# Top-32 attention: the second head's exponentials move ahead of the transpose copies in even units

## The diff under test

In the even units from 2 to 14, ScalarE's list of work has the same entries in another order. The shift and the first half of the exponentials of head x = 1 stand ahead of the copies of transposed pieces 4 and 5, and the second half stands ahead of the last two score copies and of the copies of pieces 6 and 7. Nothing else differs.

```diff
@@ -763,11 +763,11 @@
                         fetch(w + 1, range(2, 4))
                         turned(g, range(2, 4))
                         fetch(w + 1, range(4, 6))
+                        exponentials(w, 1, [0])
                         turned(g, range(4, 6))
-                        exponentials(w, 1, [0])
+                        exponentials(w, 1, [1])
                         fetch(w + 1, range(6, SC))
                         turned(g, range(6, TU))
-                        exponentials(w, 1, [1])
                 turned(GROUPS - 1, range(TU))
                 gathered(GROUPS - 1)
                 context_turned(GROUPS - 1)
```

## The computation

```python
scores = jnp.einsum('bthd,bghd->bhtg', Q, K) / np.sqrt(DH)      # b 4, h 4, t 256, g 4096, d 32
scores = jnp.where(vision_mask[:, None, None, :], scores, -jnp.inf)
topv, topi = jax.lax.top_k(scores, K_TOP)                       # K_TOP = 32
probs = jax.nn.softmax(topv, axis=-1)
attn = jnp.zeros_like(scores).at[bi, hi, ti, topi].set(probs)
attn_mean = attn.mean(axis=1)
V = x_vision @ Wv
c_t = jnp.einsum('btg,bgd->btd', attn_mean, V)
```

## Where the time went without the edit

| what | before |
|---|---|
| time, median of 3 runs | 3194.37 us |
| time of the profiled execution | 3180.09 us |
| its span | 3178.2 us |
| its granted TensorE clock, mean | 0.862 |
| TensorE matmuls busy | 2501.1 us (79%) |
| VectorE busy | 1600.1 us (50%) |
| ScalarE busy | 1040.1 us (33%) |
| GpSimd busy | 848.9 us (27%) |
| VectorE, `mask` (L570), 128 instructions | 155.8 us, 1280 ns each |
| ScalarE, exponentials of halves (L695), 64 instructions | 126.6 us, 2002 ns each |
| ScalarE, `fetch` copies (L666), 128 instructions | 125.0 us, 1009 ns each |

### Profiler output for the unedited kernel

How to read it: one execution, slowest core, us unless ns; L and a number is a source line. 1 busy time by engine, 2 the same in 40 slices (tenths; PEclk the granted TensorE clock), 3 DMA queues, 4 the chain that set the end, 5 groups by cost and what they waited for, 6 DMA issues and landing times. The chain is left out here.

```text
span 3178.2 us, 60262 instructions
## 1 busy us (share of the span) xinstructions
PE 2501.1 (79%) x24642; PEld 1689.3 (53%) x24642; DVE 1600.1 (50%) x3452; ACT 1040.1 (33%) x1271; POOL 848.9 (27%) x477
## 2 busy tenths in 40 slices
PE   5687786440577585978999999999998589998588
PEld 3444353410524363346766676677675347777366
DVE  4988989648431444015445444444551445544442
ACT  4465655302202121113344334333432023333111
POOL 0433345100000000002666566566565100000000
PEclk9677677665588797989999999999999689999689
DMA  3020101000000101030010010010000200000342
GB/s 108 15 66 31 50 31 40 3 19 10 14 7 27 42 2 30 0 75 1 2 41 1 2 41 1 2 26 16 1 2 1 81 1 3 3 3 3 161 188 104
DMA packets 63445, 99.68 MB, mean 31 GB/s; under 512 B 8199, under 2 KB 48923, under 8 KB 58829
## 3 DMA queue, kind: packets, MB, share of 16 engines
q1 hardware_dynamic: 62988, 95.77, 9.7%
q0 software_dynamic: 192, 0.13, 0.0%
HBM read 94.76 MB, written 1.05 MB: 30 GB/s over the span
## 5 line engine op out<-in xcount | busy, mean ns | idle before, releaser
L1806 POOL TENSOR_TENSOR ctx_total<-ctx_total,ctx_pT 128x1024 f32<-128x1024 f32 x240 | 565.0, 2354 | 351.5 <-ACT ctx_pT L2003 349.7
L1969 DVE TENSOR_REDUCE ctx_tops<-ctx_sc 128x1 f32<-128x512 f32 x512 | 329.3, 686 | 274.9 <-PE ctx_sc L1894 270.5
L2003 ACT ACTIVATE ctx_pT<-ctx_work 128x1024 f32<-128x1024 f32 x256 | 262.2, 1024 | 542.3 <-PE ctx_work L1853 536.4
L1825 PE MATMUL ctx_acc<-ctx_pT,ctx_v 128*64 128x256 f32 x2048 | 278.2, 392 | 1.2 <-DVE ctx_o_all L1957 1.1
L1853 PE MATMUL ctx_work<-ctx_qT,ctx_kT 64*128 64x256 f32 x2048 | 263.0, 376 | 0.0
L482 DVE MAX8 topk_cand<-topk_s 128x8 f32<-128x128 f32 x1024 | 226.3, 278 | 22.1 <-ACT topk_s L666 21.6
L1853 PEld LDWEIGHTS ctx_work<-ctx_qT,ctx_kT 64*128 64x128 f32 x2048 | 196.2, 188 | 33.9
L1881 PEld LDWEIGHTS ctx_proj<-ctx_wv,ctx_ctxR 64*128 64x128 f32 x3072 | 191.1, 189 | 19.6 <-DVE ctx_v L1981 13.1
L1881 PE MATMUL ctx_proj<-ctx_wv,ctx_ctxR 64*128 64x128 f32 x3072 | 195.5, 274 | 7.0 <-DVE ctx_v L1981 4.8
L1867 PE MATMUL ctx_proj<-ctx_ctxR,ctx_wk 64*128 64x256 f32 x1536 | 192.1, 384 | 4.0 <-ACT ctx_kTb L2009 3.1
L352 POOL TENSOR_TENSOR topk_s<-topk_s 128x1024 f32<-128x1024 f32 x60 | 141.7, 2378 | 190.4 <-DVE topk_s L570 188.2
(11 more groups left out here) (611 smaller groups left out, 4211.3 us busy)
## 6 DMA issues: line engine op xcount, KB each, us to landing
moe_w<-in_moe_w_dram SPq DMA_DIRECT2D x32, 1024.0 KB, 7.7
topk_ctxc<-in_ctxT_dram SPq DMA_DIRECT2D x64, 192.0 KB, 3.0
topk_ctx<-in_ctx_dram SPq DMA_DIRECT2D x4, 3072.0 KB, 13.8
ctx_ctxR<-in_ctxT_dram SPq DMA_DIRECT2D x64, 192.0 KB, 3.8
mlp_w<-in_L_xattn_W_dram SPq DMA_DIRECT2D x2, 1024.0 KB
branches_vw<-in_lat_ws_dram SPq DMA_DIRECT2D x1, 1536.0 KB, 6.9
branches_v<-in_lat_ww_dram SPq DMA_DIRECT2D x1, 1536.0 KB, 15.2
keep_x<-in_x_dram SPq DMA_DIRECT2D x1, 1024.0 KB, 5.3
```

The lines of the kernel that those rows point to most:

```text
L1806: ins = nc.gpsimd.tensor_tensor(sums, sums, p, ALU.add)
L1825: ins = nc.tensor.matmul(acc[H2[e], 0:T], v[:, slot, g, e * CD:(e + 1) * CD], pT[:, s % PS, e, j, :], start=(g == 0), stop=(g == KT_N - 1))
L1969: nc.vector.tensor_reduce(tops[:, k, w // TPB:w // TPB + 1], sc[:, (2 * w + e) % 3, :], X, ALU.max).then_inc(max_free, 1)
L2003: nc.scalar.activation(pT[:, s % PS].rearrange("p e j t -> p e (j t)"), work[:], ACT.Exp).then_inc(p_ready, 1)
```

## Measured

The kernel now needs 0.77% less time.

| | before | changed kernel |
|---|---|---|
| median of 5 runs, us | 3194.16 (3188.60 to 3195.24) | 3167.60 (3160.23 to 3178.55) |
| ratio, 95% interval | | 0.9923 [0.9898, 0.9949] |
| time of the profiled execution, us | 3180.09 | 3172.73 |
| its span, us | 3178.2 | 3170.8 |
| its granted clock | 0.862 | 0.859 |

The account below looks back on a forecast made before the run. VectorE was taken to set the pace, idling mainly in 40.2 us of mask waits for exponentials. Lasting gains of 13.3 and 2.4 us sum to 15.7 us, giving 3179 us, between 3170 and 3188; faster by over 0.2% with 0.83.

Parts of the forecast that it names:

- Main cause: VectorE's waits of masks for exponentials, 40.2 us in 17 waits, 31.5 us of it in the seven changed even units.
- That units 4, 8, 12 and 14 keep their gain: Waits of 3.2, 2.7 and 1.7 us in units 4, 8, 12, with 5.7 us of unit 14, last: 13.3 us.
- The 1.5 us wait that the forecast left in unit 14: Piece 5 copied only at 566.76, second half ending at 569.3, so 1.5 of unit 14's 7.2 us stay.
- That most of the gain of units 2, 6 and 10 is given back: Units 3, 7, 11 wait on a chain from copies of pieces 6 and 7, only 0.8 us earlier: 2.4 us kept.
- The base: Time of the kernel before on which the forecast rests: 3194.37 us, median of three runs.
- the two terms: Gains kept: 13.3 us in units 4, 8, 12 and 14, and 2.4 us after units 2, 6 and 10.
- The way to slower: TensorE idles longer, its clock falls earlier in three key projections; eight more slow rounds each add 24 us: 3203; slower 0.04.
- The rival that the clock elsewhere had been moved by the change: Repeat's theory B: new order moves the clock elsewhere too; time lower by 24.6 us or more, ahead 81.8 us; no chance given.

Follow-up runs that it names:

- second set: The changed kernel once more, no edit, beside the kernel before: 3167.88 us (8 runs), ratio 0.9938 [0.9911, 0.9965], 19.8 us less.

## Looking back

### Why the prediction missed its range, and where it was right

The forecast added 15.7 us of gain and said 3179 us, in a range from 3170 to 3188. Measured were 3167.6 us, and 3167.9 in a second set.

**Main cause: right.** The change took away time in which VectorE stood before the masks of head 1 with nothing to multiply by, because ScalarE had the exponentials listed behind the copy of a piece of the transposed sum (piece 5 of 0 to 7) that TensorE had not made. VectorE's wait for exponentials fell from 40.2 to 21.4 us between the two traces, 18.8 us. The stretch from the first mask of unit 0 to the first mask of unit 15, in which all changed units lie, fell by 18.65 us, from 524.56 to 505.91. On a second trace of each it was 526.76 and 506.17.

**That units 4, 8, 12 and 14 keep their gain: right.** The forecast said 13.3 us. One of its readings was 1.0 us too high: it gave unit 8 a wait of 2.7 us, where VectorE's timeline in the trace has 1.68

```profile
364.03 2.48 DVE L570 SCALAR_TENSOR_TENSOR topk_s<-topk_s,topk_top,topk_e 128x1024 f32<-128x1024 f32 x2 [1.68 <-ACT topk_e L695]
```

so that its own rows make 12.3 us. With the new order in these four alone the kernel took 3172.4 us beside 3187.1, and the distances from their first masks to the next unit's fell by 12.6 us in the mean of three traces each. The 1.5 us wait that the forecast left in unit 14 was there in one trace of four with the new order in that unit (1.57 us). In the first trace of the changed kernel nothing was left: the second of the two score rounds that TensorE runs some 5 us ahead of these masks took 1.02 us there, at the upper clock level, and 1.92 us in the trace with the wait, and TensorE came to piece 5 of the sum 1.6 us sooner.

**That most of the gain of units 2, 6 and 10 is given back: right in mechanism, the size was the failed term.** Behind these units TensorE projects the next batch entry's keys; the time from the first mask of such a unit to the first mask two units later is a crossing. The forecast let the three crossings keep 0.8 us each, 2.4 in all, and measured were 2.0 each, 6.1 in all. Its reason was that the copies of pieces 6 and 7, which release TensorE for the projection, come 0.8 us earlier "as one exponential less stands between them". But one exponential stands between piece 5 and these copies in either order; what left that place is the shift, 1.0 us, and TensorE's wait for the copies fell by about that, from 2.40 to 1.40 us in most crossings. The forecast also took TensorE's own work up to the projection as fixed. It is not. These are the last matmuls with the context ahead of the projection, in unit 10 of a second trace of the kernel before:

```profile
438.20 4.55 PE L419 MATMUL topk_acc<-topk_ctx,topk_pT 128*128 128x192 f32 x16 [2.40 <-ACT topk_pT L703]
```

and of the changed kernel:

```profile
429.25 2.87 PE L419 MATMUL topk_acc<-topk_ctx,topk_pT 128*128 128x192 f32 x16 [1.40 <-ACT topk_pT L703]
```

In the old order TensorE stood idle for 2.40 us before them in nine crossings of nine, and in five of these the sixteen matmuls then took 4.37 to 4.55 us, at a granted clock of 0.62 to 0.65 over them. In the new order it stood idle for 1.13 to 1.40 us, and they took 2.87 us in twelve of twelve, in four traces, at a granted clock of 1.00 in the three of the first trace. That is 0.9 us in the mean on top of the 1.2 us by which the matmuls started earlier, together the 2.1 us by which the projection moved. The trace of the kernel before, on which the forecast rests, had two fast crossings and one slow, so the cost was in it and was not read. That the shorter idle time is what kept the clock up fits these counts, but no run changed the idle time alone.

With the first half of head 1's exponentials ahead of pieces 4 and 5, and the second half left behind pieces 6 and 7, which brings them forward by one exponential more, there was no idle time there, the sixteen took 2.77 us, the three crossings were shorter by 9.7 us more, and the kernel took 3158.8 us. So the crossings follow TensorE's chain, and half of the change alone makes the stretch 5.5 us shorter than all of it.

**The base: 7 us off.** 3194.37 us was the median of three runs that lay close together. In the next set the same program had a median of 3187.05 us over 29 runs, from 3170.78 to 3201.73. From 3187.05 the forecast step of 15.7 us would have come to 3171.4, inside the range. Of the 11.1 us between 3178.7, the sum as forecast, and 3167.6, 7.3 are then the base and 3.0 the two terms (3.7 us too little in the crossings, 0.7 us too much in the other four units); the last 0.8 us is within the scatter. All five runs of the kernel before in the first set took 3188.6 us or more, so it is not shown that chance alone made that base high; the changed kernel's two medians differ by 0.3 us. That three runs agree within 3 us is no proof that the median is known that well, and the range should have been wider by it.

**The way to slower, a clock that falls earlier so that more score rounds behind the key projections are slow: did not come.** Of the 72 such rounds in nine crossings 47 took over 1.5 us in the old order and 49 in the new. Ahead of the projection TensorE waited less, and the clock was at the lower level in fewer of the matmuls with the context, not in more.

**The rival that the clock elsewhere had been moved by the change: fell.** The first comparison gave 26.6 us, 8 more than the stretch; but the part ahead of the stretch took 74.5 us in one trace of the kernel before and 81.3 in another, and 81.8 and 81.9 with the change; and the part behind ran from 2573.8 to 2587.4 us over eight traces, with no order by kernel. The second comparison gave 19.8 us, close to the 19.6 us by which the mean stretch fell.

**Where the gain went back: in ScalarE's order.** With the last exponential of units 3, 7 and 11 put ahead of four score copies, these three units took 111.7 us instead of a mean of 121.3, as long as in the old order (111.3). The stretch fell by 5.3 us only, from a mean of 506.0 to 500.8, since TensorE then waited 2.5 to 4.5 us for a score copy, ended its eight rounds 1.9 us later each time, and units 4 and 8 took 4.5 us more. What stays open is how much of this the clock adds, since no run held it.

### What to carry to other kernels

When an engine that takes its work in order copies for one consumer and computes for another, look for the instruction at which it waits: work that is ready and that the pacing engine needs belongs ahead of it, and cost nothing here where it fitted into the wait. Put ahead of copies that another engine waits for, it is not free: there each exponential of 2.0 us made TensorE's rounds 1.9 us late. Then follow each gain to the next place where another engine sets the pace: seven like waits were removed here, four kept their whole gain and three about a third of it. Copies that feed the start of the next long chain may deserve the earlier place more than the wait that shows most: leaving the second exponential last brought back waits in the masks and yet made the stretch 5.5 us shorter.

### What the runs showed of the hardware

TensorE's clock in the same instructions of the same program differs from run to run. The four large matmuls of a score round of unit 0 took 1.02 us in one execution, at the upper clock level (2.4 GHz), and 1.95 in another, at the lower (1.2 GHz), 7 us of span in all, with the same work ahead of them. Over 41 runs of one kernel the mean granted clock lay between 0.855 and 0.864 and the time between 3170.8 and 3201.7 us, with a correlation of -0.82. The Trainium skill, "TensorE: Matmul & The Clock Gate", section "What's actually happening", says that the number of slow matmuls at the start of one kernel varies from run to run, with the phase of the activity monitor; the traces agree in that the slow rounds come and go without a change ahead of them, here 44 us into the span and not at its start, but none shows the monitor's phase.

An idle gap of 2.40 us of TensorE was followed by sixteen matmuls that ran in part at the lower level (4.37 to 4.55 us, granted clock 0.62 to 0.65) in five cases of nine, one of 1.13 to 1.40 us in none of twelve (2.87 us). The gap is not the whole reason, as four of the nine stayed at the upper level (2.87 us).
